# First expert group: turns of tile pairs behind the first layers, a second PSUM bank for them, weights rounded behind the first evacuation

### What is the reference?

```python
xn = _layernorm(x)
x = x + gnn(xn, edges) + mix(xn)          # gnn: gather, segment sums and max, then
                                          # relu(gn_weight * hc * rsqrt(var + eps) + gn_bias)
# ffn on z = _layernorm(x), all eight experts for every node:
w = softmax(z @ Wr + br)
h = relu(bn(z @ W1[e] + b1[e]))
h = relu(bn(h @ W2[e] + b2[e]))
x = x + sum_e w[:, e] * (h @ Wo[e] + bo[e])
```

### Which lines change?

In the opening group the third pair of an expert goes to bank 7 (not for expert 2), the others stay in bank 6. A turn waits for the add of the pair that was in its bank before, and one in bank 7 also for the last reader of what the router keeps there. Turns 7 and 8 move behind the second expert's first layer, and turns 5 and 6 behind the first expert's. `upper(e + 2)` moves from ahead of the first evacuation to behind it and a `norm_pair`. `bias_parts` moves ahead of the group, and the opening front's temporary goes to PSUM bank 2.

```diff
+def pairs_of(e):
+    return range(EARLY + 3 * e, min(EARLY + 3 * e + 3, PAIRS_OF_TILES))
+
+def pair_bank(j):
+    if j < EARLY:
+        return 4 + j % 2
+    return 7 if (j - EARLY) % 3 == 2 and (j - EARLY) // 3 != 2 else 6
+
+def pair_before(j):
+    return max(i for i in range(j) if pair_bank(i) == pair_bank(j))
...
@@ scalar, group
-                    if opening and e + 2 < EX:
-                        upper(e + 2)
                     if e + 1 < EX:
                         evac(0, g, e + 1, w, (e + 1) * KD)
...
                         norm_pair(EARLY + 1 + 3 * e)
+                    if opening and e + 2 < EX:
+                        upper(e + 2)
                     evac(1, g, e, w, e * KD)
...
-            for j in range(6, EARLY + 1):
+            for j in range(6, EARLY):
                 norm_pair(j)
             evac(0, 0, 0, EDGE, 0)
+            norm_pair(EARLY)
             group(0, 0, EDGE, GN)
@@ tensor, turn_pair
-                to = bank[4 + j % 2 if j < EARLY else 6]
+                to, e = bank[pair_bank(j)], (j - EARLY) // 3
                 pe.wait_ge(chunk_normed, j + 1)
-                if j >= 2:
-                    pe.wait_ge(branch_added, j - 1 if j <= EARLY else j)
+                if pair_bank(j) in [pair_bank(i) for i in range(j)]:
+                    pe.wait_ge(branch_added, pair_before(j) + 1)
+                if pair_bank(j) == 7:
+                    if e < 2:
+                        pe.wait_ge(logits_shifted, 1)
+                    else:
+                        pe.wait_ge(router_parts_made, 4)
@@ tensor, group
                         first(g + 1, 1 - gb, w_next)
+                    if opening and e == 0:
+                        for j in range(7, EARLY):
+                            turn_pair(j)
...
                     if e == 2:
+                        if opening:
+                            pe.wait_ge(branch_added, pairs_of(1)[2] + 1)
                         weights_out(g, gb, w, w_before)
...
-            for j in range(5, EARLY):
+            first(0, 0, EDGE)
+            for j in range(5, 7):
                 turn_pair(j)
-            first(0, 0, EDGE)
             group(0, 0, EDGE, 0, GN)
@@ vector, front
                 y, t = ln[:, 2, 0:ng], ln[:, 3, 0:ng]
+                opening = isinstance(G, int) and G == 0
+                if opening:
+                    t = bank[2][:, 0:ng]
@@ vector, group
-                        if (e, place) == (3, 3) and isinstance(g, int) and g == 0:
-                            bias_parts()
                     between(-1)
+                    if opening and e == 0:
+                        for j in range(7, EARLY):
+                            add_pair(j)
...
             front(0, (6, -1), 0, EDGE)
-            for j in range(5, EARLY):
+            bias_parts()
+            for j in range(5, 7):
                 add_pair(j)
             split(0, 0, 0, EDGE)
```

More of the change, by code:

```diff
@@ L1168, in group @@
             def group(g, gb, w, w_before, w_next):
+                opening = isinstance(g, int) and g == 0
                 for e in range(EX):
-                    pairs = range(EARLY + 3 * e, min(EARLY + 3 * e + 3, PAIRS_OF_TILES)) if isinstance(g, int) and g == 0 else ()
+                    pairs = pairs_of(e) if opening else ()
                     if e + 1 < EX:
@@ L1586, in add_pair @@
                 v.wait_ge(chunk_turned, j + 1)
-                v.tensor_tensor(x1, x1, bank[4 + j % 2 if j < EARLY else 6][0:w, 0:tiles * D], ALU.add).then_inc(branch_added, 1)
+                v.tensor_tensor(x1, x1, bank[pair_bank(j)][0:w, 0:tiles * D], ALU.add).then_inc(branch_added, 1)
             def front(G, step, gb, w=GN, pairs_ready=PAIRS_OF_TILES):
@@ L1624, in front @@
                     v.wait_ge(front_root_made, G + 1)
-                    if isinstance(G, int) and G == 0:
+                    if opening:
                         ch(v.reciprocal(y, ln[:, 1, 0:ng]))
@@ L1711, in group @@
                 for e in range(EX):
-                    pairs = range(EARLY + 3 * e, min(EARLY + 3 * e + 3, PAIRS_OF_TILES)) if opening else ()
+                    pairs = pairs_of(e) if opening else ()
                     def between(place):
```

### What does the profiler show before the change?

How to read it: one execution, slowest core, us unless ns; L and a number is a source line. 1 busy time by engine, 2 the same in 40 slices (tenths; PEclk the granted TensorE clock), 3 DMA queues, 4 the chain that set the end, 5 groups by cost and what they waited for, 6 DMA issues and landing times.

```text
span 3212.1 us, 42698 instructions
## 1 busy us (share of the span) xinstructions
PE 1437.6 (45%) x7699; PEld 1192.0 (37%) x7699; DVE 2119.7 (66%) x5304; ACT 1544.4 (48%) x4964; POOL 1699.1 (53%) x1786
## 2 busy tenths in 40 slices
PE   5211111222222122222200000078789999999998
PEld 4111111111111111111100000067688888888898
DVE  6555555655555577777755555489767776767776
ACT  3344444444444476666644444446644443333443
POOL 6577777777777777777777777677310000000000
PEclk9555555555555555555555555589899999999999
DMA  7566666666666666666666666633200000000000
GB/s 211 174 223 227 225 222 225 230 230 225 224 224 224 221 223 225 225 220 224 221 211 211 211 211 211 223 60 56 69 6 8 7 8 8 8 8 7 14 8 11
DMA packets 176737, 479.82 MB, mean 149 GB/s; under 512 B 41928, under 2 KB 99368, under 8 KB 151544
## 3 DMA queue, kind: packets, MB, share of 16 engines
q1 hardware_dynamic: 112424, 358.07, 29.2%
q0 software_dynamic: 60720, 119.54, 15.9%
q10 hardware_dynamic: 3488, 0.86, 0.1%
HBM read 153.71 MB, written 324.64 MB: 149 GB/s over the span
## 4 chain that ended last, share of the span: by engine, by line
PE 31%; POOL 28%; issue 18%; DMA 13%; DVE 6%; ACT 4%; POOLq 0%; DVEq 0%; ACTq 0%; SPq 0%
POOL R L589 26%; PE bank L1112 17%; DMA R<-scratch_table,iw 11%; PE bank L1128 9%; PE bank L1063 3%; DVE AUX L1543 2%; ACT bank L694 2%; POOL R L570 1%; ACT bank L693 1%; DVE R L1411 1%; PE bank L1137 1%; DMA scratch_table<-TB 0%; ACT L693 0%; DVE R L1408 0%; PE bank L1093 0%
## 5 line engine op out<-in xcount | busy, mean ns | idle before, releaser
L589 POOL DMA_INDIRECT R<-scratch_table,iw x1568 | 1481.7, 945 | 477.8 <-issue 451.0
L1408 DVE SCALAR_TENSOR_TENSOR R<-R,AUX,bank 128x128 f32<-128x128 f32 x1568 | 537.5, 343 | 746.1 <-ACT bank L694 723.5
L693 ACT ACTIVATE bank<-R 128x128 f32<-128x128 f32 x1568 | 425.4, 271 | 854.1 <-DMA R<-scratch_table,iw 847.4
L1411 DVE SCALAR_TENSOR_TENSOR R<-R,AUX,bank 128x256 f32<-128x256 f32 x1568 | 742.9, 474 | 0.2 <-issue 0.2
L694 ACT ACTIVATE bank<-R 128x128 f32<-128x128 f32 x1568 | 552.3, 352 | 0.0
L964 PE MATMUL bank<-AUX 128*128 128x224 f32 (+2 forms) x588 | 235.4, 565 | 622.9 <-DVE CB L1426 385.0
L819 ACT ACTIVATE TB<-bank,bnb,bns 128x512 f32<-128x512 f32 (+1 forms) x416 | 289.5, 749 | 417.5 <-PE bank L1112 417.1
L964 PEld LDWEIGHTS bank<-AUX 128*128 128x128 f32 x588 | 161.5, 329 | 682.3 <-issue 432.8
L1689 DVE CAST TB_rounded<-TB 128x1024 fp32r<-128x1024 f32 (+1 forms) x208 | 138.7, 667 | 238.1 <-PE bank L1112 152.1
L1128 PE MATMUL bank<-R_rounded,TB_rounded 128*128 128x256 f32 x1568 | 270.1, 284 | 3.2 <-DVE X L1703 3.2
L1691 DVE TENSOR_TENSOR TB_rounded<-TB,TB_rounded 128x1024 fp32r<-128x1024 f32 (+1 forms) x208 | 242.6, 1166 | 7.1
(11 more groups left out here) (303 smaller groups left out, 2453.2 us busy)
## 6 DMA issues: line engine op xcount, KB each, us to landing
scratch_sums<-R SPq DMA_DIRECT2D x196, 1024.0 KB, 5.4
scratch_maxes<-R SPq DMA_DIRECT2D x196, 512.0 KB, 3.0
R<-scratch_table,iw POOLq DMA_INDIRECT x1568, 3.3
AUX<-scratch_xt SPq DMA_DIRECT2D x147, 128.0 KB
scratch_xt<-AUX SPq DMA_DIRECT2D x49, 128.0 KB
X<-in_x SPq DMA_DIRECT2D x3, 2048.0 KB, 19.4
out_y<-X SPq DMA_DIRECT2D x10, 512.0 KB
AUX<-in_L_ffn_W SPq DMA_DIRECT2D x16, 256.0 KB, 5.1
```

The costliest lines, as they stand in the source:

```text
L589: pool.indirect_dma_start(out=ring[:, u, 0:RW], out_offset=None, in_=tbl[:, :], in_offset=bass.IndirectOffsetOnAxis(ap=iw[:, u:u + 1], axi ...
L693: act.activation(pair[u % PR][:, 0:BF], ring[:, u, 0:BF], ACT.Copy)
L1408: v.scalar_tensor_tensor(out=stm[:, u, :], in0=stm[:, pv, :], scalar=neg[:, bass.ds(w * U + u, 1)], in1=pair[u % PR][:, 0:BF], op0=ALU.add ...
L1411: v.scalar_tensor_tensor(out=sts[:, u, :].rearrange("p (a b) -> p a b", a=2), in0=sts[:, pv, :].rearrange("p (a b) -> p a b", a=2), scalar ...
```

### How fast was the old version?

| stretch | us | PE busy | DVE busy | ACT busy | POOL busy | granted clock |
|---|---|---|---|---|---|---|
| whole span | 3212.1 | 1437.6 | 2119.7 | 1544.4 | 1699.1 | 0.68 |
| 2284-2299, ahead of the first layer | 15 | 9.74 | 10.86 | 12.94 | 8.30 | 0.50 |
| 2299-2312 | 13 | 10.33 | 6.39 | 8.89 | 4.28 | 0.89 |
| 2312-2322 | 10 | 9.26 | 5.95 | 8.77 | 4.19 | 0.86 |
| 2332-2342 | 10 | 7.40 | 7.41 | 7.06 | 4.16 | 1.00 |
| 2352-2363 | 11 | 6.71 | 7.67 | 3.21 | 4.23 | 0.84 |
| 2373-2460 | 87 | 87.00 | 60.02 | 33.82 | 0.00 | 1.00 |
| 2460-3212 | 752 | 738.94 | 536.02 | 294.55 | 0.00 | 0.99 |

### Faster or slower?

About level: a run takes 0.35% more time than it did.

The kernel took 3225.15 us (median of 6 runs, 3223.66 to 3227.28) against 3212.76 us before (6 runs, 3211.48 to 3214.26). The ratio is 1.0035, with a 95% interval of 1.0025 to 1.0045: slower by 0.35%, where 3212.3 us and no change beyond 0.2% were forecast.

What follows compares the result with a forecast made beforehand. Bound by TensorE's order of work together with VectorE's: a pair's turn waits until its bank is added to X3. About +2.3 us, then -3.8 for the last turn, near -1.5: 3212.3 us, range 3208 to 3216.

Steps and rivals of the forecast that it cites:

- the length of the chain: Opening group, one first layer to the next: evacuation, pair, rounding and GpSimd's subtraction take 10.1 us, against about 10.2 before.
- slack: Middle experts of the opening group: the chain takes their slack and holds them at its pace, 10.1 us against about 10.2.
- GpSimd's six subtractions: Opening group, last link before the next first layer: GpSimd's subtraction for expert e+2's weights takes 4.16 us.
- The first layer: Opening group, first link of the chain: from the layer's start at 2331.73 to its evacuation at 2333.86 is 2.13 us.
- case for a slower kernel: Six first layers: TensorE idles for GpSimd's chain, its clock falls, some 0.6 us each; 3.8 us, 3216 us; slower chance 0.03.
- The yardstick: Opening group before the change: the next first layer came about 10.2 us later, at the turn of 2341.96.
- head start: Start of the opening group: first layer some 3 us sooner, as two of four turns move behind it; lost at once.
- the first turn in bank 7: Opening group, third turn: in bank 7 it waits for the shifted logits, so the head start of some 3 us goes.
- the fifth expert's: Turn of 2341.96: now in bank 7, waits for the lower router part until 2344.96, 3.0 us later, part coming back.
- The sum of the rest: Whole opening group: about +2.3 us into the seventh expert, then -3.8 for the last turn, near -1.5 us in all.
- what the opening group loses reaches the end whole: Behind the opening group, about 3% of the span, TensorE is full, so whatever the group gains reaches the end whole.

### Why was the prediction wrong?

**The main cause of the outcome is the later rounding of the weights.** It was moved behind the first layer's evacuation and a pair, and so tied each expert's first layer to the one before through evacuation, pair, rounding and GpSimd's subtraction. Moved alone in the old kernel, it gives 3224.94 us beside 3214.35. With it put back in the new kernel, all else kept, the time is 3212.32 us beside 3214.35. The whole change gave 3225.15 beside 3212.76.

**The step that failed is the length of the chain.** The chain itself was foreseen. The prediction set it at 10.1 us from one first layer to the next, added up from durations of the kernel before, and called that no longer than the 10.2 us that the step then took (10.61 from layer to layer). So it would only use up slack. Measured in the new kernel: 13.19 us, from 2326.49 to 2339.68. Two terms are off:

- GpSimd's six subtractions were put at 4.16 us and took 5.93. In the old kernel they ran mostly between VectorE's splits of the hidden layers (a cast, then a subtraction of two SBUF operands): the six from 2334.03 met none. Now they begin together with the subtraction of one split and meet the whole next split. VectorE's timeline of the new kernel beside the subtractions that ran from 2320.54 to 2326.43:

```profile
2320.43 0.96 DVE L1720 TENSOR_TENSOR TB_rounded<-TB,TB_rounded 128x768 fp32r<-128x768 f32 x1
...
2322.40 0.69 DVE L1718 CAST TB_rounded<-TB 128x768 fp32r<-128x768 f32 x1
2323.12 1.36 DVE L1720 TENSOR_TENSOR TB_rounded<-TB,TB_rounded 128x768 fp32r<-128x768 f32 x1
```

and single GpSimd instructions of the same six:

```profile
2320.54 1.44 POOL L635 TENSOR_TENSOR AUX_rounded<-AUX,R_rounded 128x256 fp32r<-128x256 f32 x1 [7.70 <-ACT R_rounded L889]
...
2321.95 0.72 POOL L635 TENSOR_TENSOR AUX_rounded<-AUX,R_rounded 128x256 fp32r<-128x256 f32 x1
2322.64 1.03 POOL L635 TENSOR_TENSOR AUX_rounded<-AUX,R_rounded 128x256 fp32r<-128x256 f32 x1
2323.63 1.44 POOL L635 TENSOR_TENSOR AUX_rounded<-AUX,R_rounded 128x256 fp32r<-128x256 f32 x1
```

  The rows read as taking turns. GpSimd's subtraction of 2320.54 began 0.11 us behind VectorE's of 2320.43: VectorE's kept its 0.96 us and GpSimd's took 1.44 in place of 0.72. VectorE's of 2323.12 began while GpSimd's of 2322.64 was running and took 1.36; GpSimd's next, of 2323.63, began inside it and took 1.44. The 1.03 us of the one between is beside the cast. These three delays are the 1.75 us by which the six got longer. With VectorE's subtraction replaced by a memset in the opening group, six GpSimd subtractions took 4.5 to 4.8 us, the last six 5.22, and the time was 3215.9 us beside 3212.05. The Trainium skill, "SBUF — State Buffer", "Who interferes with whom", says that VectorE with two SBUF inputs contends with a GpSimd instruction that reads SBUF, and that the port pair they share is an exclusive lock. The trace agrees: 0.96 and 1.44 us where VectorE began first, 1.36 us where it began second.
- The first layer, put at 2.13 us to its evacuation, took 3.54 (2326.49 to 2330.03): TensorE had stood idle 3.21 us for the subtraction, and the granted clock was 0.50 in the layer's first 2.0 us, which is the lower of its two levels; in the old kernel it was 1.00 from 2332 to 2342. The prediction had this only in its case for a slower kernel, at 0.6 us a time.

  These two, 1.77 and 1.41 us, are the 3.1 us by which the distance passed the forecast; the other terms held within 0.11 us each. That case for a slower kernel (TensorE idle for the chain ahead of each first layer, and its clock lowered) named the right mechanism, but at 3216 us and with a chance of 0.03.

  The yardstick was off too. The chain was held against one distance of the old kernel. The three ahead of it were 8.6, 9.6 and 9.6 us, so that even 10.1 us would have lengthened them. Over the six distances from expert 1's first layer to expert 7's the old kernel took 62.3 us and the new one 78.1; 3.4 us of head start bring the loss to 12.4.

**Waits came back where waits were taken away.** The prediction had the first turn in bank 7 wait for the shifted logits, and the fifth expert's for the lower router part, 3.0 us later than before, partly given back. In the new kernel those waits were 5.6 and 4.9 us. But with the rounding put back they were 4.1 and 3.3 us, and that kernel wasn't slower. There they cost nothing that the old waits for adds (13.9 us in all) hadn't cost. The 1.5 and 1.6 us by which they were longer in the new kernel came with the later rounding.

**What held.** The sum of the rest was near -1.5 us. With the rounding put back, the last first layer started 81.2 us behind the norm's last step and 82.75 before, 1.55 us sooner, in one execution of each; the times, with a ratio of 0.9996 (0.9986 to 1.0005), can't confirm a gain of that size. That what the opening group loses reaches the end whole held as far as the medians show it: 12.4 us there, 12.4 us in the medians, though the two profiled executions are 10.7 us apart.

**Making the chain shorter gives part of the loss back.** With the rounding still behind the evacuation but ahead of the pair of 1.09 us, the time was 3218.93 us beside 3214.35, and the idle time of TensorE for GpSimd fell from 10.6 to 4.8 us. How the loss divides between the slower subtractions, VectorE's longer queue and the clock isn't shown: the run with the memset changed all three.

### What carries over to other kernels?

When a step moves into a loop of dependences, its links can't be priced at the durations that they had elsewhere: look at what will run beside each of them at its new place. GpSimd's work on SBUF operands beside VectorE's two-operand work is such a case, 4.2 us against 5.9. A chain that just fits its slack (10.1 in 10.2 us) is to be read as a risk on the slower side, as every extra link is paid once per round, and a TensorE that had to wait can pay again in its clock, as it did here by 1.41 us in the distance measured.

### What did the hardware show that was not expected?

- Both engines lose time when they meet, each behind the other in turn: VectorE's subtraction of two 128x768 operands took 0.96 us where it began first and 1.36 where it began beside a running GpSimd subtraction. Its casts met GpSimd too (0.56 us in free places, up to 1.12 beside it), its memsets did not (0.70 us each time).
- The clock behind a gap isn't told by the gap's length alone. With the rounding moved alone, the first two multiplies behind waits of 2.03 and 2.07 us took 1.01 us, and behind waits of 2.36, 2.77 and 2.43 us 0.61 to 0.62. The clock fell within the first two gaps (0.74 and 0.75 on average over them, 0.50 in the 2 us behind). Over the other three it stayed at 1.00, but in the 2 us behind those of 2.77 and 2.43 us it was 0.68 and 0.83 on average, with TensorE busy: there it fell only after the work had begun again. What TensorE did ahead of the gaps differed, and no run here isolates that.
